# A transformer layer on one core: attention lagged by two blocks, embeddings ahead of the block loop, and the opening of the feed-forward part interleaved

### What is the reference?

```python
# x (8,1,128,512) -> 8x8 patches, 1024 tokens for each of 8 images
h = einsum(patches, W) + b + pos_embed              # E = 64
# linear attention; every sum runs over the 8 images, one token position at a time and 8 heads
xn = layernorm(h)
q, k, v = xn @ Wq.T + bq, xn @ Wk.T + bk, xn @ Wv.T + bv
q = softmax(q, axis=-1) * sqrt(d); k = softmax(k, axis=-2)    # reshaped to heads of (C, R*hd)
h = h + einsum(q, einsum(k, v))
# feed-forward: 8 experts, top 2 of the gate kept by a mask
mask = one_hot(top_k(layernorm(h) @ Wg + bg, 2)).sum(-2)
y = einsum(gelu(einsum(xn2, W1) + b1), W2) + b2
h = h + einsum('ted,te->td', y, mask)
```

### Which lines change?

In the block loop, the embedding leaves the step: blocks 0 to 4 are embedded before the loop, 5 and 6 in step 0 and 7 in step 1. Attention of block s - 2 and the query transposes of block s - 1 now run in step s, while the context stays at s - 1; the loop's steps run to NH + 1 and the separate code for the last block is gone. The tokens' transposes go to the bank of the query transposes instead of the embedding's. In the prologue the four left patch groups are transposed before the weights and all go to ScalarE, and the copy's element order differs. In the opening of the feed-forward part, the residual add, sum and centring of group 2 are placed between the steps of groups 0 and 1, the token half of the first up projections runs before the mask is known, half of the first mask copy moves from ScalarE to VectorE, the 26 filler transposes become 3, and group 0 is written out by itself. Cut to its core:

```diff
@@ -199,7 +199,7 @@
...
-        mask_ps, xmm_ready = sem("mask_ps"), sem("xmm_ready")
+        mask_ps, xmm_ready, xmm_first = sem("mask_ps"), sem("xmm_ready"), sem("xmm_first")
@@ -209,7 +209,7 @@
...
-        STEPS = range(-2, NH - 1)
+        STEPS = range(0, NH + 2)
@@ -248,8 +248,8 @@
...
-            return (pt[:].rearrange("k b g (m a f) -> k f a (b g m)", m=2, a=2)[:, 4 * t:4 * t + 4],
-                    ps[:, t, :].rearrange("k (f a c) -> k f a c", f=4, a=2))
+            return (pt[:].rearrange("k b g (m a f) -> k (b g m) a f", m=2, a=2)[:, :, :, 4 * t:4 * t + 4],
+                    ps[:, t, :].rearrange("k (f a c) -> k c a f", f=4, a=2))
@@ -348,11 +348,14 @@
...
+            for g in range(2):
+                normalise1(g)
+            centre1(2)
+            values_bias(0)
             for s in STEPS:
-                at_block(centre1, s + 2)
-                at_block(values_bias, s)
                 at_block(normalise1, s + 2)
-            values_bias(LAST)
+                at_block(centre1, s + 3)
+                at_block(values_bias, s + 1)
 
             pool.wait_ge(rounded, 6)
@@ -397,7 +400,7 @@
...
-            for t in range(1, 8, 2):
+            for t in (0, 1, 2, 3, 5, 7):
@@ -412,7 +415,7 @@
...
                 act.wait_ge(xnt_ps, g + 1)
-                nc.scalar.activation(xnt[:, g].rearrange("k b c -> k (b c)"), ps[:, B_EMB, :], ACT.Copy)\
+                nc.scalar.activation(xnt[:, g].rearrange("k b c -> k (b c)"), ps[:, B_EQT, :], ACT.Copy)\
                     .then_inc(xnt_ready, 1)
@@ -447,35 +450,33 @@
...
 
+            squares1(0)
+            squares1(1)
+            tokens1(0)
             for s in STEPS:
+                at_block(exp_queries, s)
+                at_block(squares1, s + 2)
+                at_block(tokens1, s + 1)
+                at_block(values, s)
+                at_block(keys_max_copy, s)
                 at_block(context_scaled, s - 1)
-                at_block(exp_queries, s)
-                at_block(keys_max_copy, s)
-                at_block(values, s)
-                at_block(tokens1, s + 1)
-                at_block(squares1, s + 2)
                 at_block(exp_keys, s)
                 at_block(queries_copy, s)
@@ -486,9 +487,9 @@
...
-            def mask_copy(u, p):
+            def mask_copy(u, p, tokens=range(GT)):
                 act.wait_ge(mask_ps, u + 1)
-                for t in range(GT):
+                for t in tokens:
                     ins = nc.scalar.activation(xm[p][E:KM, t * P:(t + 1) * P], ps[32 * t:32 * t + NM, B_GATE, 0:P],
                                                ACT.Copy)
                 ins.then_inc(xmm_ready, 1)
@@ -512,16 +512,20 @@
...
             tokens_high(0, 0)
             tokens_high(1, 1)
-            mask_copy(0, 0)
+            mask_copy(0, 0, range(2))
             squares(2, 0)
-            group(0, 0, first=True)
+            for pair in range(4):
+                gelu(0, pair, False)
+            tokens_high(2, 0)
+            mask_copy(1, 1)
+            squares(3, 1)
@@ -544,7 +548,7 @@
...
-            for t in range(0, 8, 2):
+            for t in (4, 6):
@@ -655,62 +659,76 @@
...
-            for s in STEPS:
-                at_block(queries_max, s)
-                at_block(keys_max_of_h, s)
-                at_block(queries_minus_max, s)
-                at_block(keys_max, s)
-                at_block(keys_inverse, s - 1)
-                at_block(keys_diagonal, s)
-                at_block(embed, s + 2)
-                at_block(sum1, s + 2)
-                at_block(keys_minus_max, s)
-                at_block(mean1, s + 2)
-                at_block(queries_sum, s)
-                at_block(attended, s - 1)
-                at_block(squares_sum, s + 2)
-                at_block(queries_inverse, s)
-                at_block(variance, s + 2)
-                if s == -2:
-
+            for g in range(5):
+                if g == 4:
                     dve.wait_ge(bias_rounded, 2)
                     nc.vector.scalar_tensor_tensor(out=bias_rows[:], in0=bias_round[:].bitcast(F32),
                                                    scalar=bias_coef[:, 1:2], in1=bias_part[:],
                                                    op0=ALU.mult, op1=ALU.add).then_inc(biasr_ready, 1)
+                embed(g)
+                if g % 2 == 0:
+                    sum1(g // 2)
+                    mean1(g // 2)
+                else:
+                    squares_sum(g // 2)
+                    variance(g // 2)
+
+            for s in range(NH):
+                queries_max(s)
+                at_block(queries_sum, s - 2)
+                keys_max_of_h(s)
+                at_block(queries_inverse, s - 2)
+                if s:
+                    at_block(mean1, s + 2)
+                queries_minus_max(s)
+                if s < 2:
+                    embed(5 + 2 * s)
+                at_block(attended, s - 2)
+                keys_max(s)
+                keys_diagonal(s)
+                at_block(squares_sum, s + 2)
+                at_block(variance, s + 2)
+                at_block(keys_inverse, s - 1)
+                keys_minus_max(s)
+                if s == 0:
+                    embed(6)
+                at_block(sum1, s + 3)
...
-            keys_minus_max(LAST)
-            keys_inverse(LAST - 1)
+            queries_sum(LAST - 1)
+            queries_inverse(LAST - 1)
             queries_sum(LAST)
             queries_inverse(LAST)
+            attended(LAST - 1)
             keys_inverse(LAST)
-            attended(LAST - 1)
             attended(LAST)
 
@@ -763,18 +781,16 @@
...
-            def group(u, p, done=True, routing=True, prep=True, norm=True):
+            def group(u, p, routing=True, prep=True, norm=True):
                 if routing:
                     route(u + 1, 1 - p)
-                if done:
-                    experts_copy(u - 1, 1 - p)
+                experts_copy(u - 1, 1 - p)
                 if norm:
                     centre(u + 3, 1 - p)
                 if prep:
                     dve.wait_ge(up_ps, 4 * u + 4)
                     split_tokens(u + 2, p)
-                if done:
-                    result(u - 1, 1 - p)
+                result(u - 1, 1 - p)
                 if norm:
                     variance2(u + 3, 1 - p)
@@ -784,14 +800,23 @@
...
             attended_rest()
             centre(1, 1)
+            dve.wait_ge(att_ready, NH + 1)
+            residual(2)
             variance2(1, 1)
             split_tokens(0, 0)
+            sum2(2, 0)
             route(0, 0)
+            minus_mean(2, 0)
+            dve.wait_ge(mask_ps, 1)
+            for t in range(2, GT):
+                nc.vector.tensor_copy(xm[0][E:KM, t * P:(t + 1) * P], ps[32 * t:32 * t + NM, B_GATE, 0:P])\
+                    .then_inc(xmm_first, 1)
             split_tokens(1, 1)
-            dve.wait_ge(att_ready, NH + 1)
-            centre(2, 0)
             variance2(2, 0)
-            group(0, 0, done=False)
+            route(1, 1)
+            split_tokens(2, 0)
+            centre(3, 1)
+            variance2(3, 1)
@@ -818,16 +843,17 @@
...
-            keep_clock(20, 7)
-            pe.wait_ge(ld_w, 16 * 4)
-            for n in range(4):
-                mm = nc.tensor.transpose(ps[:, 7, n * E:(n + 1) * E],
-                                         w_rows[:, n].rearrange("o a e -> o (a e)"), ident[0:E, 0:E])
-            mm.then_inc(wt_ps, 1)
+            keep_clock(50, 7)
...
-                if t == 0:
-                    keep_clock(8, 0)
+                if t == 4:
+                    transpose_weights()
@@ -836,15 +862,13 @@
...
-            pe.wait_ge(pt_act, 4)
-            pe.wait_ge(pt_dve, 4)
+            pe.wait_ge(pt_act, 6)
+            pe.wait_ge(pt_dve, 2)
@@ -852,11 +876,10 @@
...
                 pe.wait_ge(xn_ready, g + 1)
-                pe.wait_ge(h_ready, min(g + 2, NH))
-                if g:
-                    pe.wait_ge(xnt_ready, g)
+                if g >= 2:
+                    pe.wait_ge(eqt_ready, g - 1)
                 for b in range(4):
-                    mm = nc.tensor.transpose(ps[:, B_EMB, b * P:(b + 1) * P], xn[:, g, b * P:(b + 1) * P], ident[:])
+                    mm = nc.tensor.transpose(ps[:, B_EQT, b * P:(b + 1) * P], xn[:, g, b * P:(b + 1) * P], ident[:])
                 mm.then_inc(xnt_ps, 1)
 
@@ -900,7 +923,8 @@
...
                 pe.wait_ge(eq_ready, g + 1)
-                if g:
+                pe.wait_ge(xnt_ready, min(g + 2, NH))
+                if g == LAST:
                     pe.wait_ge(eqt_ready, g)
                 for n in range(4):
@@ -933,33 +958,27 @@
...
+            for g in range(4):
+                embed(g)
+                keep_clock(6 if g < 3 else 8, B_CTX)
+            transpose_tokens(0)
+            embed(4)
+            pe.wait_ge(biasr_ready, 1)
+            pe.wait_ge(zeroed, 10)
             for s in STEPS:
-                if s == 0:
```

(144 more changed lines are left out.)

### Where does the old version spend its time?

How to read it: one execution, slowest core, us unless ns; L and a number is a source line. 1 busy time by engine, 2 the same in 40 slices (tenths; PEclk the granted TensorE clock), 3 DMA queues, 4 the chain that set the end, 5 groups by cost and what they waited for, 6 DMA issues and landing times.

```text
span 260.4 us, 4959 instructions
## 1 busy us (share of the span) xinstructions
PE 240.1 (92%) x1544; PEld 167.3 (64%) x1544; DVE 185.9 (71%) x539; ACT 141.5 (54%) x263; POOL 82.9 (32%) x98
## 2 busy tenths in 40 slices
PE   5388799999999878899999999999999999999993
PEld 5378689999998768645646546556465564654541
DVE  1587478998987577777777787787787778756122
ACT  1060155457855721686576666657657657665640
POOL 8212546657763532330330232133033033110000
PEclk9887999999999997799999999999999999999999
DMA  7991011100154000000100000000000000000101
GB/s 150 230 192 57 32 40 44 43 38 6 40 156 209 3 0 3 3 0 0 23 21 0 20 20 20 0 20 20 0 20 20 0 20 20 14 7 20 24 8 32
DMA packets 18959, 10.25 MB, mean 39 GB/s; under 512 B 11950, under 2 KB 17710, under 8 KB 18816
## 3 DMA queue, kind: packets, MB, share of 16 engines
q1 hardware_dynamic: 16704, 8.88, 13.8%
q10 hardware_dynamic: 2112, 1.05, 2.0%
q0 software_dynamic: 128, 0.13, 0.3%
HBM read 5.86 MB, written 4.19 MB: 39 GB/s over the span
## 4 chain that ended last, share of the span: by engine, by line
PE 62%; DVE 18%; POOL 6%; ACT 6%; issue 4%; DMA 3%; DVEq 0%; ACTq 0%; POOLq 0%
PE ps L998 22%; PE ps L990 13%; PE ps L991 11%; DMA w_rows<-in_L_attn_Wv_dram 3%; PE ps L975 3%; PE ps L1010 3%; PE ps L818 2%; POOL xc L328 2%; DVE s L580 2%; DVE kdiag L616 2%; ACT x_sb L411 2%; DVE qmax L592 2%; DVE s L565 2%; DVE h_sb L558 1%; ACT pt L403 1%
## 5 line engine op out<-in xcount | busy, mean ns | idle before, releaser
L502 ACT ACTIVATE pt<-ps 128x1024 f32<-128x1024 f32 x64 | 64.5, 1025 | 50.9 <-PE ps L991 50.5
L998 PE MATMUL ps<-pt,w_sb 128*64 128x512 f32 x256 | 61.8, 604 | 0.0
L990 PE MATMUL ps<-xhl,w_hh 128*128 128x512 f32 x128 | 55.0, 430 | 0.0
L991 PE MATMUL ps<-xm,w_aug 82*128 82x512 f32 x128 | 52.0, 406 | 0.0
L363 POOL TENSOR_TENSOR rstd<-var,minus_half 128x4 f32<-128x4 f32 x16 | 16.1, 1008 | 103.0 <-DVE var L718 103.0
L990 PEld LDWEIGHTS ps<-xhl,w_hh 128*128 128x128 f32 x128 | 24.7, 193 | 18.1 <-ACT pt L502 12.4
L998 PEld LDWEIGHTS ps<-pt,w_sb 128*64 128x64 f32 x256 | 15.6, 136 | 28.4 <-issue 23.8
L991 PEld LDWEIGHTS ps<-xm,w_aug 82*128 82x128 f32 x128 | 24.9, 194 | 4.9
L869 PE MATMUL ps<-w_bd,x_pt 128*128 128x128 f32 x192 | 25.3, 275 | 0.0
L869 PEld LDWEIGHTS ps<-w_bd,x_pt 128*128 128x128 f32 x192 | 24.6, 192 | 0.7
L725 DVE TENSOR_TENSOR xhl<-ps,xhl 64x256 fp32r<-64x256 f32 x32 | 13.5, 423 | 13.3 <-ACT xhl L487 12.7
(11 more groups left out here) (112 smaller groups left out, 398.6 us busy)
## 6 DMA issues: line engine op xcount, KB each, us to landing
residual_by_patch<-h_sb SPq DMA_DIRECT2D x8, 256.0 KB, 2.0
h<-residual_by_patch SPq DMA_DIRECT2D x1, 2048.0 KB, 7.8
out_dram<-xc SPq DMA_DIRECT2D x16, 128.0 KB, 2.0
x_sb<-in_x_dram ACTq DMA_DIRECT2D x4, 256.0 KB, 7.0
x_sb<-in_x_dram SPq DMA_DIRECT2D x4, 256.0 KB, 8.4
w_raw<-in_L_ffn_W_dram SPq DMA_DIRECT2D x2, 256.0 KB
posb<-in_L_tok_pos_embed_dram SPq DMA_DIRECT2D x1, 256.0 KB, 10.1
aug_raw<-in_L_ffn_W_dram SPq DMA_DIRECT2D x1, 256.0 KB
```

What stands on the lines that cost most here:

```text
L502: nc.scalar.activation(hid[:, pair], ps[:, at:at + 2, :], ACT.Gelu).then_inc(hid_ready, 1)
L990: nc.tensor.matmul(ps[:, bank, :], w1_hh[:, e, :], xhl[p][:], start=True, stop=False)
L991: mm = nc.tensor.matmul(ps[:, bank, :], w_aug[:, e * HID:(e + 1) * HID], xm[p][:], start=False, stop=True)
L998: mm = nc.tensor.matmul(ps[k * E:(k + 1) * E, B_DOWN, :], w2_sb[:, 2 * pair + k, :], hid[:, pair, k, :], start=False, stop=(pair == 3), sk ...
```

### How fast was the old version?

| what | value |
|---|---|
| measured time, median of 3 | 263.88 us (261.32 to 264.54) |
| profiled execution, its own time | 262.23 us |
| its span, and mean granted clock | 260.4 us, 0.974 |
| busy: PE, DVE, ACT, POOL | 240.1, 185.9, 141.5, 82.9 us |
| 48 to 59 us (block loop): busy PE, DVE, ACT, POOL | 11.00, 10.29, 6.48, 6.15 us; granted clock 1.00 |
| 92 to 103 us (opening of the feed-forward part) | PE 8.76, DVE 8.46 us; granted clock 0.86 |
| 103 to 114 us (first group) | PE 9.55, DVE 7.68 us; granted clock 0.83 |
| 140 to 250 us (group loop) | PE 110.00, DVE 78.89 us; granted clock 1.00 |
| VectorE's first `qmax` of block 0, of block 1, of block 7 | start at 30.08, 38.12, 83.82 us |
| last attended block and first residual add | start at 90.23, 91.22 us |
| down projections of group 0, second half; of group 1 | start at 116.34, 125.73 us |

### What was predicted before the run?

TensorE's stream was taken to set the block loop's step and the untouched group loop. Gains of 2.7 (loop), 0.6 (prologue) and 3.0 us (opening) summed to 6.3 us; forecast 257.3 us, range 251 to 262.5.

### Faster or slower?

The edit saved 3.5% of the run time.

The kernel after took 254.81 us (median of 4, 253.55 to 257.65) beside 264.15 us before (median of 4): a ratio of 0.9653, interval 0.9546 to 0.9759. The run of after lies 1.6% above the fastest, 253.55 us, and counts as a slow run, so the ratio is taken from the other three. The two traces show 4.5 us of the 9.3 us, and the rest has to be read with that in mind.

A forecast was written before the change was run, and what follows sets the result against it.

The forecast's parts named there:

- the three parts: Block loop 2.7 us, prologue 0.6 us and feed-forward opening 3.0 us, the gains summed to 6.3 us.
- The step that failed: Block loop: TensorE, busy 11.00 of 11 us, sets the step, about 6.7 us after; VectorE close behind at 10.29.
- The loop's gain: Block loop: three more embeddings run before block 0, so the loop loses about 2.7 us of TensorE matmuls.
- The prologue: Left patches stop waiting for weights; ScalarE starts copies some 2.5 us earlier but has six: 0.6 us gained.
- The opening: Feed-forward opening: mask wait 1.7 us, copy 0.5, early up matmuls 1, closer packing 0.5, clock 0.7 back: net 3.0 us.
- The forecast of the other side: First groups at the lower clock without fillers, plus a wait in each two-block-lag step: 267 us; slower by over 2%: 0.07.

### Why was the prediction right, and where it was not?

The forecast was 257.3 us within 251 to 262.5; 254.81 us was measured, a gain of 9.3 us where 6.6 (6.3 in the sum) was forecast. The number held; one step of the reasoning and the size of each of the three parts did not.

**The main cause is the block loop: its step fell from 7.60 to 6.70 us because both engines that limited it were relieved at once.** Moving the embedding of each block ahead of the loop took 0.89 us out of TensorE's step. VectorE lost the embedding's add of 0.67 us, and the new order took its wait for the squares from 0.64 to 0.15 us. In the new kernel with one embedding put back in each step, the three steps that had one took 7.60 us again, though VectorE had 0.88 us of waits in them, and the kernel took 257.82 us. In the profiled pair the loop accounts for 5.25 us, from block 0's maximum of the queries (`qmax`) to the first residual add, 61.14 us before and 55.89 after.

**The step that failed: that TensorE alone sets the step of the loop and VectorE is only close behind.** It was half of the truth. With 0.67 us of matmuls taken out of every step of the kernel before, the step stayed at 7.60 us; with 0.40 us taken out of VectorE's it stayed at 7.63. Both were limits of the same length, so a sum that priced only TensorE's matmuls named the right step (about 6.7 us) partly by luck: VectorE could follow only since its own wait had gone too. The trace had it: a 0.64 us wait for the squares in every step and a 0.88 us `kdiag`, beside TensorE without a gap. The Trainium skill, page "SBUF — State Buffer", section "Who interferes with whom", has VectorE and GpSimd share a port pair under an exclusive lock; the trace of before agrees, `kdiag` (a 64x64 `TENSOR_SCALAR`) ending about 0.05 us after GpSimd's multiply, at 56.32 and 56.27 us.

**The loop's gain was mis-sized: 2.7 us forecast, 4.6 measured.** The 4.6 us are the 5.25 us above, less 0.61 us by which block 0's `qmax` came later behind the first embedding; two more profiles of the new loop have the same 67.6 us from the first embedding to the residual add (before 72.2). The forecast counted three embeddings and left the gaps around the first and last blocks at 3 us in all. Over the 61.14 us before TensorE was idle for 2.52 us, and over the 55.89 us after for 1.29: the gaps shrank too. In block 0's step it had been idle for 1.08 of 8.04 us and is never idle in the 6.30 us now. The six later steps lost 6.01 us, since four of the embeddings left them and the lag moved one block's attention behind the last block; 2.50 us came back there. The traces do not split the rest of the surplus further.

**The prologue: 0.6 us forecast, 1.65 measured.** The forecast had ScalarE's copies as the limit at 0.93 us each. They took 0.60 us in the new element order. With that order alone in the kernel before, the first embedding came 4.53 us behind the last regrouping, where a kernel with the old order and equally slow transposes took 5.04: about 0.5 us. In before it was 4.66 us and in after 2.71. The larger part of this gain has two candidates, and which it is stays open. The 16 transposes of the left half now run before the right half arrives. And 50 fillers in a row stand ahead of them instead of 20 and, 3.94 us of idle time later, 8: in before the granted clock was 0.50 from 12 to 14 us, and those 8 took 0.22 us each, where in after it was 1.00; at that level a filler takes 0.11 us (35 in 3.98 us, later in the same trace). An estimate from these rows gives the pace up to 1.2 us: 8 times 0.11 us, and 4.09 us for 32 transposes where after took about 1.9 us from start to start for 16. The forecast put the pace at nothing.

**The opening: 3.0 us forecast, about 1.7 measured**, and not clear of noise: the new loop with the old opening took 256.55 us (0.9612 to 0.9806 of before), the full change 254.81. The chain did get 2.67 us shorter up to the first matmul of the experts that needs the mask. In the profiled run the clock took it back: group 0 and most of group 1's up projections ran at the lower of TensorE's two levels, 1.2 GHz, with 0.43 us from one 512-column matmul to the next where 0.24 us is the pace at 2.4 GHz. The forecast had allowed 0.7 us for this. From the residual add to the second half of group 1's down projections that run took 36.24 us, but two other kernels with the same opening took 34.36 and 33.21 us, and the old opening took 34.43 to 35.81 us in four; so what differs between runs of one opening, the clock among it, is as large as what the order is worth. TensorE also waited 1.27 us for the second mask, where it waited 0.26 us before. That is no price of the new order: the old opening has a wait of 1.21 us at the same place in both traces in which group 0 ran at 2.4 GHz throughout, and 0.26 us in the two in which it ran partly at 1.2 GHz. With 26 fillers back in front of the first mask the kernel took 254.23 us: a later first mask and, in its profile, a full clock came to the same time as an early mask and, in some runs, a slow group. The Trainium skill, page "TensorE: Matmul & The Clock Gate", Part 1, "What's actually happening", says that the throttled state is the default and activity releases it; the trace agrees as far as it goes. In after the granted clock fell only in this opening, after TensorE had been busy for 2.18 us of the 4 us from 92 to 96 and for 1.59 of the next 2.7, and it was 1.00 again in the dense groups from 113.5 us on.

The forecast of the other side, slow groups for long behind the missing fillers and a wait in each lagged step, did not come: the low stretches ended by 114 us, and a step with the two-block lag and no embedding took 6.70 us, TensorE's matmuls without a gap.

Left open: whether embeddings ahead of the loop with the old VectorE order would have gained anything, what the early transposes and TensorE's pace are each worth in the prologue, and what part of the 9.3 us is spread between runs (the profiled pair shows 4.5).

### What carries over to other kernels?

When a loop's step is equal to one engine's busy time and another engine's round has a wait in every step, ask what each takes alone: take work out of one at a time and see whether the step moves. If it moves for neither, a change has to relieve both, and its gain ends at the next limit (6.7 to 6.8 us here). Work that does not depend on the step can go into idle time ahead of the loop. In an opening chain, compare the time that fillers cost with what their clock gives back, because here they were even. And before a difference of 2 us in such a chain is put down to an order of instructions, look at other traces of the same code: here they differ by 3 us.

### What did the runs show of the hardware?

A VectorE `TENSOR_SCALAR` whose operands are all in SBUF stretched when it met a GpSimd multiply of 128x512: the same 64x64 `kdiag` took 0.25 us alone and 0.83 to 0.89 us beside it, and the `mean` of 128x8 went from 0.16 us to between 0.60 and 0.78 us when the new order put it there. A stall of half a microsecond thus moved from one instruction to another and did not go away. This is the timeline of after, GpSimd's multiply and then VectorE's `mean`:

```profile
49.67 1.04 POOL L346 TENSOR_TENSOR xc<-xc,rstd 128x512 f32<-128x512 f32 x1
```

It ends at 50.71 us, and the `mean` that began at 50.06 at 50.74. A copy out of PSUM of 128x512 fp32 came every 0.93 us on either engine (3.70 us for four; VectorE's took 1.03 us each) when it read in order and scattered its writes. It took 0.60 us (ScalarE) and 0.69 us (VectorE) when four neighbouring elements were written together and the reads jumped instead; in a kernel where only this order and one unrelated maximum were changed, both copies took just that.

The opening's clock moved between traces with the same code. In three traces of the opening with 3 fillers, most of group 0's up projections started 0.43 us apart; its first down projections took 2.8 us in one and 1.9 us in two.
